# Two-layer graph attention: the second row of scores moved behind the first turned mask chunk

### Which function is being tuned?

```python
def attention0(x, feat, adj):                      # layer 0; layer 1 is alike, with x @ W and elu
    h = feat @ W.T + b
    f1, f2 = h @ w1 + b1, h @ w2 + b2
    logits = f1[:, None] + f2[None, :]
    coefs = softmax(leaky_relu(logits, 0.01) + where(adj > 0, 0, -1e9))
    return coefs @ x

x = layernorm(x + attention0(x, feat, adj))
x = layernorm(x + attention1(x, adj))              # elu(softmax(...) @ (x @ W1))
return x
```

### What was edited?

The second row of scores on TensorE, with its wait, moves from in front of the extremes to behind the turn of mask chunk 0. Two unread products between it and the extremes go, and the three behind the turn become one. ScalarE's copy of that row moves from behind mask chunk 0 to behind the first exponential. The first 256 KB of x are issued ahead of adjacency chunk 1 in place of behind it.

```diff
--- before.py
+++ after.py
@@ -413,8 +413,8 @@
             for b in range(BLOCKS):
                 sp.dma_start(flat(feat[:, K * b:K * b + K, :]), feat_v[b]).then_inc(feat_loaded[b], 16)
             load_chunk(0)
+            load_x_block(0)
             load_chunk(1)
-            load_x_block(0)
             for n in range(2, CHUNKS):
                 load_chunk(n)
                 if by_dma(n - SLOTS):
@@ -614,8 +614,6 @@
             act.wait_ge(b0_turned, 1)
             A.activation(b_col[:, :], misc[0][:, P:P + 1], ACT.Copy).then_inc(b_col_kept, 1)
             make_mask(0)
-            act.wait_ge(s1_rows_done, 2)
-            A.activation(r_rows[:, 0, BLOCK:2 * BLOCK], acc[1][1][:, :], ACT.Copy).then_inc(s1_rows_kept, 1)
             make_mask_half(1, 0)
 
             act.wait_ge(bound_parts_made, 1)
@@ -626,6 +624,8 @@
             act.wait_ge(first_r_args_made, 1)
             half = r_rows[:, 0, 0:BLOCK]
             A.activation(half, half, ACT.Exp, scale=k0).then_inc(r_first_ready, 1)
+            act.wait_ge(s1_rows_done, 2)
+            A.activation(r_rows[:, 0, BLOCK:2 * BLOCK], acc[1][1][:, :], ACT.Copy).then_inc(s1_rows_kept, 1)
             make_mask_half(1, 1)
             act.wait_ge(second_r_args_made, 1)
             half = r_rows[:, 0, BLOCK:2 * BLOCK]
@@ -1248,9 +1248,6 @@
             pe.wait_ge(biases_loaded, 16 * 3)
             mm(misc[0][:, P:P + 2], b0_row, ones[0:1, 0:2], start=True, stop=True).then_inc(b0_turned, 1)
             mm(acc[1][0][:, :], u_pair[:, 0:1].to_broadcast([P, P]), feat_t[:, 0:BLOCK], start=True, stop=True).then_inc(s1_rows_done, 1)
-            pe.wait_ge(feat_t_kept, 2)
-            mm(acc[1][1][:, :], u_pair[:, 0:1].to_broadcast([P, P]), feat_t[:, BLOCK:2 * BLOCK], start=True, stop=True).then_inc(s1_rows_done, 1)
-            keep_busy(2)
             pe.wait_ge(extremes_made, 1)
             pe.wait_ge(u_rows_kept, 1)
             turn(misc[1][0:2, 256:256 + P], extremes[:, :], ident[:, :]).then_inc(ext_turned, 1)
@@ -1260,7 +1257,9 @@
             mm(misc[1][:, 400:402], ones[0:2, :], ext_diag[:, :], start=True, stop=True).then_inc(bound_done, 1)
             mm(misc[0][:, 404:406], ones[0:1, :], b_two, start=False, stop=True).then_inc(shift_done, 1)
             turn_mask(0)
-            keep_busy(3)
+            pe.wait_ge(feat_t_kept, 2)
+            mm(acc[1][1][:, :], u_pair[:, 0:1].to_broadcast([P, P]), feat_t[:, BLOCK:2 * BLOCK], start=True, stop=True).then_inc(s1_rows_done, 1)
+            keep_busy(1)
 
             def turn_r0():
                 pe.wait_ge(r_factors_made, 1)
```

### Where does the old version spend its time?

One profiled execution on the slowest core, in us unless ns is written; L12 is line 12 of the kernel. 1 busy time (PEld: TensorE's weight loads), 2 busy tenths in 40 slices (PEclk: granted clock), 3 DMA queues, 4 the chain that ended last, 5 costly groups with the idle time before them and its releaser, 6 DMA issues.

```text
span 502.0 us, 4770 instructions
## 1 busy us (share of the span) xinstructions
PE 486.2 (97%) x1335; PEld 231.4 (46%) x1335; DVE 429.8 (86%) x870; ACT 229.6 (46%) x404; POOL 136.2 (27%) x107
## 2 busy tenths in 40 slices
PE   8899999999999999999999999999999999999991
PEld 6545544444444444443444444444444444444440
DVE  5779899899968998699988998899979999799434
ACT  3777686668776786765652221113102300113132
POOL 1189995115101330013203460022101220031111
PEclk9999999999999999999999999999999999999996
DMA  8999999999999999999630000101110001001100
GB/s 301 385 356 390 349 293 359 376 330 342 330 339 378 348 349 259 355 376 351 198 117 1 21 22 0 43 1 42 42 42 1 29 14 42 1 1 42 42 22 22
DMA packets 73129, 91.72 MB, mean 183 GB/s; under 512 B 32585, under 2 KB 33166, under 8 KB 73102
## 3 DMA queue, kind: packets, MB, share of 16 engines
q1 hardware_dynamic: 69232, 84.10, 52.0%
q10 hardware_dynamic: 3870, 7.31, 4.1%
HBM read 79.83 MB, written 4.23 MB: 167 GB/s over the span
## 4 chain that ended last, share of the span: by engine, by line
PE 91%; DVE 6%; issue 1%; POOL 1%; ACT 0%; POOLq 0%; DVEq 0%; ACTq 0%
PE acc L1310 81%; PE turned L1227 3%; DVE weights L964 2%; DVE weights L960 2%; PE misc L1341 1%; PE acc L1292 1%; PE turned L1233 1%; PE misc L1329 1%; DVE agg L1061 0%; DVE rows L1006 0%; DVE rows L998 0%; PE acc L1250 0%; PE acc L1210 0%; DVE stats L1032 0%; PE acc L1216 0%
## 5 line engine op out<-in xcount | busy, mean ns | idle before, releaser
L1310 PE MATMUL acc<-weights,values 128*128 128x512 f32 x736 | 327.1, 593 | 1.5 <-DVE weights L964 0.9
L1310 PEld LDWEIGHTS acc<-weights,values 128*128 128x128 f32 x736 | 135.3, 190 | 156.5 <-issue 144.8
L964 DVE SCALAR_TENSOR_TENSOR weights<-r_rows,factor_t,mask_t 128x1024 f32<-128x1024 f32 x108 | 146.0, 1382 | 19.8 <-PE acc L1310 16.3
L1310 PE MATMUL acc<-mask_t,values 128*128 128x512 f32 x272 | 119.0, 592 | 0.0
L960 DVE SCALAR_TENSOR_TENSOR weights<-r_rows,factor_t,mask_t 128x1024 f32<-128x1024 f32 x76 | 94.2, 1278 | 8.2 <-PE acc L1310 7.0
L1310 PEld LDWEIGHTS acc<-mask_t,values 128*128 128x128 f32 x272 | 51.4, 190 | 63.1 <-issue 59.5
L597 ACT ACTIVATE mask<-adj_in 128x1024 fp8e4<-128x1024 int32 x72 | 72.1, 1049 | 7.9 <-PE acc L1310 7.1
L503 POOL TENSOR_TENSOR rstd<-variance,half_neg 128x4 f32<-128x4 f32 x16 | 28.8, 1801 | 165.0 <-DVE variance L1048 131.4
L591 ACT ACTIVATE mask_t<-adj_in 128x1024 fp8e4<-128x1024 int32 x48 | 52.4, 1138 | 13.1 <-PE acc L1310 11.1
L960 DVE SCALAR_TENSOR_TENSOR mask_t<-r_rows,factor_t,mask_t 128x1024 f32<-128x1024 f32 x36 | 46.4, 1330 | 1.7 <-PE acc L1310 1.7
L683 ACT ACTIVATE adj_in<-adj_in,shift_n,rstd 128x128 f32<-128x128 f32 x28 | 11.5, 482 | 74.0 <-DVE shift_n L1052 74.0
(11 more groups left out here) (166 smaller groups left out, 263.3 us busy)
## 6 DMA issues: line engine op xcount, KB each, us to landing
adj_in<-in_adj_dram SPq DMA_DIRECT2D x128, 512.0 KB, 6.3
mask_t<-in_L_gnn_inlayer_dram SPq DMA_DIRECT2D x8, 256.0 KB, 4.5
r_rows<-r_dram ACTq DMA_DIRECT2D x4, 512.0 KB, 6.4
x_dram<-rows ACTq DMA_DIRECT2D x8, 256.0 KB, 4.7
adj_in<-x_dram SPq DMA_DIRECT2D x8, 256.0 KB, 2.6
out_dram<-adj_in ACTq DMA_DIRECT2D x7, 256.0 KB, 2.0
mask_t<-in_x_dram SPq DMA_DIRECT2D x3, 512.0 KB, 6.5
values<-x_dram SPq DMA_DIRECT2D x6, 256.0 KB, 4.2
```

Of the source, the lines that this page charges most:

```text
L964: V.scalar_tensor_tensor(place_of(n), r_rows[:, seg % 2, :], factor_t[layer][:, jt:jt + 1], mask_bytes(g, q, k, 0, GROUP), ALU.max, ALU.mu ...
L1310: ins = mm(acc[seg % 2][b][:, :], values[:, jt, :], place_of(n)[:, b * BLOCK:(b + 1) * BLOCK], start=jt == 0, stop=jt == TILES - 1)
```

### What were the times without the change?

| what | value |
|---|---|
| median of 3 runs | 502.04 us (501.24 to 503.87) |
| the profiled execution, own time | 503.79 us |
| its span in the profile | 502.0 us |
| granted TensorE clock, mean | 0.992 |
| busy TensorE / VectorE / ScalarE / GpSimd | 97% / 86% / 46% / 27% |
| chain that ended last | TensorE 91%, VectorE 6% |

### What was expected?

The first 30 us were taken as bound by a chain from VectorE's extremes through the first weights to TensorE's products. Gain 2.3 less 1.2 lost gave 1.1 us, thus 500.9 us, range 499.4 to 503.3.

### Did it help?

The edit cost 0.67% of the run time.

The changed kernel took 506.11 us, the median of 5 runs (504.67 to 506.75), against 501.47 us (501.24 to 503.87) for the kernel before. The ratio is 1.0067 with a 95% interval of 1.0036 to 1.0098: about 3.4 us slower. It is estimated over all runs and is not the quotient of the two medians, which are 4.6 us apart.

A forecast was written before the change was run, and what follows sets the result against it.

The forecast's parts named there:

- What is won before the first products reaches the end: First 30 us, chain into TensorE's products: a microsecond won there should reach the end if later mask chunks keep up.
- The step behind the extremes comes about 2.3 us earlier: VectorE's next step after the extremes: starts near 13.6 us instead of 15.91, about 2.3 us earlier.
- The second half loses part of it again, 1.2 us: Second half of the first weights: released by GpSimd's 2.08 us pass, starting between about 17.5 and 18.6; 1.2 us lost.
- TensorE runs its four half products earlier and then waits: TensorE's first four half products: run earlier, then a wait for the second half of the first weights; no separate size.
- One mask piece is made earlier and brings the next chunks forward by about 1 us: Mask pieces on ScalarE: one is made earlier, bringing the next chunks forward by about 1 us.
- The strongest way to slower: First TensorE products: double length without filling, 2 to 3 us net, ending near 504 us; 7% for slower by over 0.5%.
- x's block early brings nothing and its delay of chunk 1 is hidden: Early x load: not waited for, so no gain; delays chunk 1 by some 0.7 us, hidden.

### Why was the prediction wrong?

The forecast was 500.9 us, with 503.3 as the upper end; 506.11 was measured. The main cause of the slowdown: the moved score row reaches GpSimd late, its pass then lies under three VectorE weights and lasts 3.52 us, TensorE waits 2.07 us for what hangs on it, and comes out of the wait at half clock. With that pass given to VectorE (0.81 us) and the rest of the change left in, the kernel took 502.88 us, 1.0007 of before (0.9989 to 1.0026), 3.2 us less than the changed kernel.

Point by point:

- **What is won before the first products reaches the end.** Right, for a loss too: the first full-width product came 2.67 us later than in the profile of before, and the span was 2.7 us longer. TensorE's waits for full-width weights from 18 to 300 us were 1.4 us in the kernel before (0.9 and 0.5, for the weights of two lines), where the forecast counted 0.9; that changes nothing here.
- **The step behind the extremes comes about 2.3 us earlier; that was to be the gain.** Against the profile of before it came 2.45 us earlier (13.46 against 15.91 us), and the first product at 18.46, with 18 forecast. But this was read from one execution, and not the usual kind. In 48 executions of the kernel before, 35 had spans of 499.4 to 500.4 us and 13 of 501.8 to 503.2; the profile, at 502.0, is one of the 13. With the early x block alone (501.58 us, ratio 1.0000), TensorE's order being as before, the trace fell among the short spans: TensorE had doubled its rate before 9 us instead of after 15, the row and the unread products ended at 11.99, before the extremes, and the step stood at 13.35 us without the change. There was nothing there to save. That all 35 are of this kind is inferred from their spans; none of the 35 was profiled, and the one trace is that of the early x block.
- **The second half loses part of it again, 1.2 us: GpSimd's pass of 2.08 us starts between 17.5 and 18.6.** This is the term that was mis-sized. Between the two profiles the first product came 1.75 us earlier and the first second-half product 0.70 us later (25.08 against 24.38): 2.45 us lost, not 1.2. The start was right, 18.55. The duration was copied from a row in which the pass ran beside one VectorE weight at most; at its new place it ran beside three in a row, until 20.29, and ended 1.79 us behind them, at 22.08. It took 3.52 us in the profiles with unread products put into the wait, too. With those weights held back, the pass started at 18.62 and took 2.24 us, and the kernel 504.26 us although VectorE idled 1.82 us. The Trainium skill, "SBUF — State Buffer", section "SBUF: two separate sides", describes the ports that GpSimd shares with VectorE instructions of two SBUF inputs as "an **exclusive lock**, not a bandwidth split". These weights read two tensors from SBUF, and the 3.52 us agree with it. The kernel before does not quite: there one such weight ran beside the last 0.6 us of the pass, and neither was longer for it (0.74 and 2.08 us).
- **TensorE runs its four half products earlier and then waits.** It did, from 23.0 to 25.07 us, and the forecast put nothing for what the wait does to the clock. The granted clock was 1.00 before it, 0.71 in the two microseconds from 25 us and 0.50 in the next two. From the first second-half product to the first full-width one took 6.89 us against 4.92 before. With four unread products in the wait it took 4.97 us again. So the wait's clock cost 1.9 us beside the wait.
- **One mask piece is made earlier and brings the next chunks forward by about 1 us.** The piece came 0.73 us earlier (18.34 against 19.07 us), but ScalarE then idled 2.72 us for GpSimd's pass, and the next piece came 2.11 us later (22.64 against 20.53).
- **The strongest way to slower: the first products at half rate once filling is taken away, about 504 us.** It came in part. Up to the first product the half rate held: the second row took 1.92 us, the turn of chunk 0 1.12 (0.66 before), the first product 1.31 (1.10). But the three products behind the turn of chunk 1 ran at the full rate (2.74 us for six matmuls), and the clock fell behind the later wait. (The filling taken away was about 2.9 us by the profile of before, 1.88 and two thirds of 1.46, and not 3.3, as one product of three stayed.) Where the row was put back in front and the unread products stayed out, it came as described: TensorE paused 2.61 us before the first product, the clock was 0.50, and the kernel took 504.84 us, 1.0042 of before (1.0022 to 1.0062), against 501.58 us, 1.0000 (0.9983 to 1.0018), for the same kernel with these products left in. So the unread products of the kernel before do hold the clock. In the changed kernel the row itself fills that place. With GpSimd's pass given to VectorE about 1 us was left (spans of 500.3 to 501.6 us against 499.4 to 500.4). In that kernel's trace TensorE ran at half clock from 13 to 19 us, behind a pause of 3.18 us in front of the extremes; as no run puts the filling back with the row moved, how much of the 1 us is the missing filling stays open.
- **x's block early brings nothing and its delay of chunk 1 is hidden.** Right in the kernel before's order: ratio 1.0000 (0.9983 to 1.0018). In the changed order it is not tested alone. With the weights held back, ScalarE waited 2.19 us for chunk 1, and the first weights started at 18.07 us, against 17.29 in the changed kernel's profile; in the kernel with the pass given to VectorE, x's block is early too, which puts its cost there at about 1 us at most.

Put together, from the trace of the usual kind with the kernel before's order on TensorE (499.5 us) to that of the changed kernel (504.7 us):

| point in time | usual kind | changed | later by |
|---|---|---|---|
| first product | 17.66 us | 18.46 us | 0.80 us |
| second half of the first weights | 19.92 us | 24.27 us | 4.35 us |
| first second-half product | 21.82 us | 25.08 us | 3.26 us |
| first full-width product | 26.74 us | 31.97 us | 5.23 us |
| span | 499.5 us | 504.7 us | 5.2 us |

The 5.2 us are the 3.26 us by which the second half is late and 1.97 us behind it, nearly all of it clock. The two executions also differ in when TensorE came to its full rate; against the profile of before, where it came late as in the changed kernel's, the first product is 1.75 us earlier, the first second-half product 0.70 us later and the first full-width one 2.67 us later, with the same 1.97 us behind the wait. Of the five runs of the changed kernel two had spans of 504.7 and 504.8 us and three of 502.8 to 503.1. The one profiled is of the longer, and which of the terms was smaller in the shorter ones is open.

### What carries over to other kernels?

A duration on GpSimd belongs to its neighbours on VectorE: before moving such a pass, look at what VectorE runs in its new place, and price it with that. Before saving a wait that one profile shows, look at the spans of the other executions; if they lie in two groups, the wait may be in the smaller one only. And unread products in a pause are to be judged by the clock behind the pause, and measured out to end with it: put into the wait, four won 2 us in the trace and nine won nothing, and the four that the kernel before had around the extremes were worth about 3 us (504.84 against 501.58 us with the row in its old place).

### What was not expected of the hardware?

- The same instructions came to the full TensorE rate at different times in different executions: the first score row, a 128x512 product at about 9 to 10 us behind the same stream in all kernels, took 2.08 us in three of the eight profiles, those of before and after among them, and 1.12 or 1.13 us in five. The spans of the kernel before lie in two groups 2 us apart (499.4 to 500.4 and 501.8 to 503.2), and so do those with x's block early (499.5 to 499.9 and 502.0). There is one trace of each group, that of before (502.0) and that with x's block early (499.5), and they differ in this.
- The granted-clock column reads 1.00 in the windows of the first 15 us of the profile of before, where the products' durations (0.96 us a matmul of 512 columns, 0.46 later) show half the rate. Once the clock has risen, the column follows each fall. The Trainium skill, "TensorE: Matmul & The Clock Gate", section "Part 1: The HAM clock gate", says that the throttled state is the default and that activity releases it; the durations agree, the column does not show it.
- TensorE's clock fell to 0.50 in or behind pauses of 2.07, 2.43, 2.61, 2.99 and 3.18 us (the changed kernel, the weights held back, the row in front, four unread products, the row bounded by VectorE). It did not behind one of 1.23 us in the kernel before, whose next product took 1.10 us, nor behind one of 1.30 us with the weights held back. A pause of 2.33 us, with the row in front, was followed by four turns at the full rate (0.66 us), and the clock fell in the next pause.
